# Second attention of a two-layer kernel: where VectorE writes the normalised rows, and how the first slots are ordered

## The edit

The rows of both norms are written one slot after their statistics, directly behind the subtraction of the maxima. The statistics of the inputs move to odd slots (for pair i + 3), those of the results to even slots (for pair i - 2), and GpSimd's powers move with them. The results reach TensorE's transposes one pair later (`LAG` = 3), so that one more turn of transposes, logits and copies stands behind the last slot, and three pairs instead of two are unrolled ahead of the loop. Ahead of the slots only pair 0 is combined and normalised; the first maximum, subtraction and sums of slot 0 then stand around the combination and the norm of pair 1.

```diff
+LAG = 3
@@ in_slots: the pairs ahead of the loop
-    for i in range(2):
+    for i in range(LAG):
         pair(i)
-    with engine.Fori(2, PAIRS - 4) as i:
+    with engine.Fori(LAG, PAIRS - 4) as i:
@@ GpSimd, slot1
                 if isinstance(b, int) and b == 0:
                     fetch_results(3, 0)
+                    root_inputs(2)
...
-                if s == 0 and between(i, 0, PAIRS - 3):
-                    root_inputs(i + 2)
-                if s == 1 and past(i, 1):
-                    root_results(i - 1)
+                if s == 0 and past(i, 2):
+                    root_results(i - 2)
+                if s == 1 and between(i, 0, PAIRS - 4):
+                    root_inputs(i + 3)
@@ VectorE, slot1
                 subtract_max1(b, s)
                 if isinstance(b, int) and b == 0:
+                    combine(1)
+                    input_statistics(1)
+                    norm_inputs(1).then_inc(c["xh"], 1)
+                    sums1(0, 0)
                     combine(2)
+                    input_statistics(2)
+                if s == 0 and between(i, 0, PAIRS - 3):
+                    normed = norm_inputs(i + 2)
+                    if isinstance(i, int) and i < 2:
+                        normed.then_inc(c["xh"], 1)
+                if s == 1 and past(i, 2):
+                    norm_results(i - 2).then_inc(c["xh"], 1)
                 if between(i, 0, PAIRS - 4):
                     combine_first(i + 3, s)
...
                 dve.drain()
-                if s == 0 and between(i, 0, PAIRS - 3):
-                    input_statistics(i + 2)
-                if s == 1 and past(i, 1):
-                    result_statistics(i - 1)
-                sums1(b, s)
-                if s == 0 and between(i, 0, PAIRS - 3):
-                    normed = norm_inputs(i + 2)
-                    if isinstance(i, int) and i == 0:
-                        normed.then_inc(c["xh"], 1)
-                if s == 1 and past(i, 1):
-                    norm_results(i - 1).then_inc(c["xh"], 1)
+                if s == 0 and past(i, 2):
+                    result_statistics(i - 2)
+                if s == 1 and between(i, 0, PAIRS - 4):
+                    input_statistics(i + 3)
+                if past(b, 1):
+                    sums1(b, s)
@@ VectorE, ahead of and behind the slots
-            for i in range(2):
-                combine(i)
-                input_statistics(i)
-                norm_inputs(i).then_inc(c["xh"], 1)
+            combine(0)
+            input_statistics(0)
+            norm_inputs(0).then_inc(c["xh"], 1)
             in_slots(dve, slot1)
             residual1(NB - 2)
+            dve.drain()
+            result_statistics(PAIRS - 2)
+            norm_results(PAIRS - 2).then_inc(c["xh"], 1)
             residual1(NB - 1)
@@ TensorE, behind the slots (ScalarE's copies follow the same order)
             turn_rows1(PAIRS + 1, inputs=False)
-            router_logits1(PAIRS - 2)
-            pe.wait_ge(c["rl_moved"], PAIRS - 1)
+            router_logits1(PAIRS - LAG)
+            pe.wait_ge(c["rl_moved"], PAIRS - LAG + 1)
             transpose_probs1(NB - 1, 1, 0)
             transpose_probs1(NB - 1, 1, 1)
             attend1(NB - 1, 1)
+            turn_rows1(PAIRS + 2, inputs=False)
             project1(NB - 1)
-            turn_rows1(PAIRS + 2, inputs=False)
+            router_logits1(PAIRS - 2)
+            pe.wait_ge(c["rl_moved"], PAIRS - 1)
+            turn_rows1(PAIRS + 3, inputs=False)
             router_logits1(PAIRS - 1)
```

More of the change, by code:

```diff
@@ L343, in _ @@
             with sp.Fori(0, PAIRS) as i:
-                sp.wait_ge(c["xh"], i + 4)
+                sp.wait_ge(c["xh"], i + LAG + 2)
                 sp.dma_start(rows_all[:, bass.ds(2 * i, 2), :], xf[:, :, :]).then_inc(c["stored"], 16)
@@ L512, in slot1 @@
                     fetch_results(i + 4, 0)
-                if s == 0 and between(i, 0, PAIRS - 3):
-                    root_inputs(i + 2)
-                if s == 1 and past(i, 1):
-                    root_results(i - 1)
+                if s == 0 and past(i, 2):
+                    root_results(i - 2)
+                if s == 1 and between(i, 0, PAIRS - 4):
+                    root_inputs(i + 3)
             in_slots(pool, slot1)
             normalise1(NB - 1, 1)
+            root_results(PAIRS - 2)
             root_results(PAIRS - 1)
@@ L682, in keep_xT @@
             def keep_xT(i):
-                act.wait_ge(c["xt_moved"], i + 4)
+                act.wait_ge(c["xt_moved"], i + LAG + 2)
                 nc.scalar.copy(xT_all[:, bass.ds(i * 2 * P, 2 * P)], xfT).then_inc(c["xt_kept"], 1)
@@ L723, in slot1 @@
                 if s == 0:
-                    if between(i, 0, PAIRS - 2) or past(i, 2):
-                        move_xT1(i + 1, inputs=between(i, 0, PAIRS - 2), results=past(i, 2))
+                    if between(i, 0, PAIRS - 2) or past(i, LAG):
+                        move_xT1(i + 1, inputs=between(i, 0, PAIRS - 2), results=past(i, LAG))
                     if between(i, 0, PAIRS - 2):
@@ L728, in slot1 @@
                 else:
-                    if past(i, 2):
-                        act.wait_ge(c["rl"], i - 1)
+                    if past(i, LAG):
+                        act.wait_ge(c["rl"], i - LAG + 1)
                     if between(i, 0, PAIRS - 2):
                         move_q1(i + 1)
-                    if past(i, 2):
-                        move_logits1(i - 2)
+                    if past(i, LAG):
+                        move_logits1(i - LAG)
                 move_v1(b, s)
@@ L740, in slot1 @@
                     move_pT1(b - 1, 2)
-                if s == 1 and past(i, 2):
-                    keep_xT(i - 2)
+                if s == 1 and past(i, LAG):
+                    keep_xT(i - LAG)
                 if past(b, 1):
@@ L752, in _ @@
             move_xT1(PAIRS + 1, inputs=False)
-            keep_xT(PAIRS - 2)
-            move_logits1(PAIRS - 2)
+            keep_xT(PAIRS - LAG)
+            move_logits1(PAIRS - LAG)
             for g in range(4):
@@ L757, in _ @@
             move_oT1(NB - 1)
[L758 to L761, removed]
+            for i in (PAIRS - 2, PAIRS - 1):
+                act.wait_ge(c["xt_kept"], i)
+                move_xT1(i + LAG + 1, inputs=False)
+                keep_xT(i)
+                move_logits1(i)
             act.wait_ge(L1.step, 1)
@@ L1070, in norm_results @@
                 dve.wait_ge(c["rstd_f"], i + 1)
-                free = [(c["xt"], i + 3)]
+                free = [(c["xt"], i + LAG + 1)]
                 if past(i, 1):
@@ L1504, in router_logits1 @@
             def router_logits1(i):
-                pe.wait_ge(c["xt_moved"], i + 4)
+                pe.wait_ge(c["xt_moved"], i + LAG + 2)
                 for s in range(2):
@@ L1513, in slot1 @@
                 if s == 0:
-                    if between(i, 0, PAIRS - 2) or past(i, 2):
-                        turn_rows1(i + 1, inputs=between(i, 0, PAIRS - 2), results=past(i, 2))
+                    if between(i, 0, PAIRS - 2) or past(i, LAG):
+                        turn_rows1(i + 1, inputs=between(i, 0, PAIRS - 2), results=past(i, LAG))
                     if between(i, 0, PAIRS - 2):
@@ L1520, in slot1 @@
                         queries1(i + 1)
-                    if past(i, 2):
-                        router_logits1(i - 2)
+                    if past(i, LAG):
+                        router_logits1(i - LAG)
                 values1(i, s)
@@ L1532, in slot1 @@
                         pe.wait_ge(c["q_moved"], i + 2)
-                    if past(i, 2):
-                        pe.wait_ge(c["rl_moved"], i - 1)
+                    if past(i, LAG):
+                        pe.wait_ge(c["rl_moved"], i - LAG + 1)
                 pe.wait_ge(c["v_moved"], b + 1)
```

## The computation

```python
x = x + L0_xattn(layernorm(x), ctx)          # 16 heads of 64
x = x + L0_ffn(layernorm(x))                 # 8 experts, the best two of each row
x = x + L1_xattn(layernorm(x), ctx, mask)    # 16 heads of 8, the change acts here
x = x + L1_ffn(layernorm(x))                 # 16 experts, the best one, and a shared one

def layernorm(x, eps=1e-5):
    return (x - mean(x)) / sqrt(var(x) + eps)
def L1_xattn(Q, K, V, mask):                 # K = V = ctx
    q, k, v = heads(Q @ Wq.T + bq), heads(K @ Wk.T + bk), heads(V @ Wv.T + bv)
    scores = where(mask == 0, -inf, q @ k.T / sqrt(8))
    return merge(softmax(scores) @ v) @ Wo.T + bo
```

## Baseline

| | us |
|---|---|
| median of 3 runs | 1253.03 (1242.73 to 1255.93) |
| the profiled execution, its own time | 1252.91 |
| its span in the profile | 1250.8 |
| busy in the span: TensorE / VectorE / ScalarE / GpSimd | 1021.5 / 626.3 / 518.2 / 575.0 |
| 800 to 900 us: TensorE / VectorE / ScalarE / GpSimd | 89.19 / 87.96 / 49.75 / 65.71, granted clock 0.82 |
| 900 to 1000 us: the same | 87.84 / 90.58 / 52.08 / 68.30, granted clock 0.91 |
| the pair from 925.71 to 942.68 us: the same | 14.28 / 16.01 / 9.26 / 12.27, granted clock 1.00 |
| the pair from 889.74 to 908.66 us: the same | 15.79 / 16.07 / 8.50 / 11.18, granted clock 0.73 |

### One profiled run, no edit

One profiled execution on the slowest core, in us unless ns is written; L12 is line 12 of the kernel. 1 busy time (PEld: TensorE's weight loads), 2 busy tenths in 40 slices (PEclk: granted clock), 3 DMA queues, 4 the chain that ended last, 5 costly groups with the idle time before them and its releaser, 6 DMA issues.

```text
span 1250.8 us, 23965 instructions
## 1 busy us (share of the span) xinstructions
PE 1021.5 (82%) x7922; PEld 775.3 (62%) x7922; DVE 626.3 (50%) x1263; ACT 518.2 (41%) x1076; POOL 575.0 (46%) x723
## 2 busy tenths in 40 slices
PE   6999999999999810059999993489888889896994
PEld 5677677777777610059999991256555555454863
DVE  4565556655565350012222222498899898461222
ACT  2555655555555400024434431245455456421530
POOL 0212122222212127755555545476677664276556
PEclk9999999999999855579999995588899899798998
DMA  9900000000000001111111111300000000001424
GB/s 343 307 9 4 4 4 8 4 4 4 8 4 4 5 17 52 51 45 52 50 42 50 42 35 34 139 23 23 23 21 25 17 18 9 10 28 57 127 82 111
DMA packets 67972, 59.30 MB, mean 47 GB/s; under 512 B 6176, under 2 KB 62752, under 8 KB 67552
## 3 DMA queue, kind: packets, MB, share of 16 engines
q1 hardware_dynamic: 61792, 46.23, 11.5%
q0 software_dynamic: 6144, 12.60, 3.2%
HBM read 30.49 MB, written 24.12 MB: 44 GB/s over the span
## 4 chain that ended last, share of the span: by engine, by line
PE 60%; POOL 14%; DVE 9%; issue 9%; ACT 3%; DMA 3%; POOLq 1%; DVEq 1%; SPq 0%; ACTq 0%
PE ps L1391 11%; POOL xrows L403 7%; PE ps L1251 6%; PE ps L1214 6%; PE ps L1404 5%; PE ps L1242 5%; PE ps L1231 5%; PE ps L1277 5%; PE ps L1219 4%; PE ps L1477 3%; POOL ew L535 2%; POOL oT L479 2%; PE ps L1483 2%; DVE smax L1082 1%; DVE sc L1084 1%
## 5 line engine op out<-in xcount | busy, mean ns | idle before, releaser
L369 POOL TENSOR_TENSOR sc<-sc,rinv 128x616 f32<-128x616 f32 x64 | 76.5, 1216 | 294.7 <-DVE rinv L845 294.7
L1021 DVE TENSOR_TENSOR kbd<-ps,qT 128x512 f32<-128x512 f32 (+1 forms) x96 | 60.0, 625 | 285.4 <-PE ps L1391 278.5
L1391 PE MATMUL ps<-qT,rows_all 128*128 128x128 f32 x1344 | 171.1, 280 | 4.2 <-ACT qT L630 2.7
L1391 PEld LDWEIGHTS ps<-qT,rows_all 128*128 128x128 f32 x1344 | 160.5, 195 | 9.5 <-ACT qT L630 7.8
L415 POOL COPY rows_all<-ew 128x1024 f32 (+1 forms) x120 | 92.8, 785 | 110.0 <-PE ps L1391 97.3
L570 ACT COPY pT<-ps 77x512 f32<-77x512 f32 x128 | 71.4, 582 | 114.7 <-PE ps L1242 114.7
L403 POOL DMA_INDIRECT xrows<-rows_all,l_place x96 | 92.8, 967 | 47.5 <-issue 28.8
L1383 PE MATMUL ps<-ident,sc 128*128 128x128 f32 x120 | 29.5, 279 | 103.1 <-DMA sc<-xrows 103.1
L1477 PE MATMUL ps<-ident,sc 128*77 128x128 f32 x512 | 86.6, 308 | 16.5 <-POOL sc L464 16.0
L673 ACT COPY pT<-ps 77x512 f32<-77x512 f32 x128 | 71.4, 578 | 50.5 <-PE ps L1477 49.9
L1404 PE MATMUL ps<-rows_all,kbd 128*128 128x128 f32 x672 | 90.9, 275 | 0.1
(11 more groups left out here) (181 smaller groups left out, 2051.3 us busy)
## 6 DMA issues: line engine op xcount, KB each, us to landing
sc<-xrows SPq DMA_DIRECT2D x30, 256.0 KB, 2.7
yrows<-sc SPq DMA_DIRECT2D x30, 256.0 KB, 2.2
ew<-in_ew SPq DMA_DIRECT2D x1, 6144.0 KB, 18.5
xrows<-zeros SPq DMA_DIRECT2D x1, 4608.0 KB, 17.8
rows_all<-xf SPq DMA_DIRECT2D x32, 128.0 KB, 2.0
xrows<-zeros SPq DMA_DIRECT2D x1, 3072.0 KB, 26.3
ew<-in_ew SPq DMA_DIRECT2D x1, 3072.0 KB, 10.4
out_x<-x_res SPq DMA_DIRECT2D x8, 256.0 KB, 3.4
```

Of the source, the lines that this page charges most:

```text
L369: nc.gpsimd.tensor_tensor(p, p, rinv[:, s, k * HALF_HEADS:(k + 1) * HALF_HEADS].unsqueeze(2) .broadcast_to([P, HALF_HEADS, SK]), ALU.mult) ...
L1391: mm = nc.tensor.matmul(ps[:, bank, o:o + P], step_in[:, s, at:at + P], xgT[:, s, k * P:(k + 1) * P], start=True, stop=True)
```

## A guess before measuring

VectorE was taken to bound the second attention, 16.0 of 17.0 us of an undisturbed pair. Savings of some 26 us over twelve pairs and 3 us at the start, less 1 us at the end, gave 28 us: 1225 us, range 1207 to 1244.

## On the chip

New time over old: 0.9704, so faster.

The changed kernel takes 1213.19 us (median of 4 runs, 1209.70 to 1214.88) against 1250.07 us (4 runs, 1242.73 to 1255.93): a ratio of 0.9704, 95% interval 0.9643 to 0.9765. Its profiled execution took 1214.54 us, its span is 1212.8 us, 38.0 us less than before.

A forecast was written before the change was run, and what follows sets the result against it.

The forecast's parts named there:

- the two pairs of writes: Second attention: normalising two tiles takes 0.60 us quiet, 1.51 (xf) and 2.46 us (xh) beside GpSimd's scaling; moving avoids it.
- VectorE would save about 2.8 us a pair: Second attention: VectorE alone would save 0.91 + 1.86 us, about 2.8 us a pair.
- the wait for the power: Second attention's norm writes: statistics and powers go a slot ahead, so this wait also goes; no separate size given.
- GpSimd would be the next limit: Second attention: two GpSimd slots without the keys wait, 14.5 us, plus context copies and small waits: about 15.8 us a pair.
- the average pair of 18.0 us: Twelve pairs before, 216.4 us, set against about 15.8 us a pair: 2.2 us times 12, some 26 us saved.
- The start: Before the slots: sums and a normalisation no longer follow the gather VectorE waited 9.96 us for; 3 us saved.
- The end: After the last slots: a longer tail of transposes and logits, mostly beside the last attention; 1 us lost.
- The strongest way to the other side: Every slot: late powers hold back residual and sums, TensorE's clock drops, pairs 19 us: 1265 us; slower by over 1% 0.06.

## Looking back

### Why the prediction was right, and where its sum was off

The main cause of the gain is that VectorE's norm writes are no longer held up by GpSimd's scaling of the probabilities. Between the maxima of slot 1 and slot 25, 12 pairs of sequences with one slot for each sequence, the writes took 48.5 us before and 15.7 us after, 32.8 us less, and this stretch went from 216.4 to 179.5 us. Two runs show it from both sides, against 1246.85 us for the kernel before beside them: with everything of the change but the place of the writes, the kernel took 1247.95 us, no gain; with the order of the kernel before and only another form of the write instruction, one that also puts out a sum of each row, it took 1212.02 us, the whole gain.

This agrees with the Trainium skill, page "SBUF — State Buffer", section "Who interferes with whom": VectorE's `tensor_scalar`, when it runs in a mode with two ports, takes the port pair that GpSimd uses, the later of the two blocks fully, and the form that also writes out its accumulator cannot enter such a mode. The runs agree in the lengths: before, the first write of a pair of `xf` (the rows for the router), which began ahead of the scaling, took 346 ns, and the second, an equal one, 1246 ns, until about the end of the first of the scaling's two instructions (1.2 us each); in the other form each took about 0.40 us beside the same scaling. No trace shows the ports or the mode itself.

Step by step:

- That the two pairs of writes, 0.60 us each where GpSimd is quiet, were stretched to 1.51 us (`xf`) and 2.46 us (`xh`, the rows for the queries) by the scaling beside them, and would shrink behind the subtraction: right. They took 0.69 and 0.59 us there.
- That VectorE would save about 2.8 us a pair: right. 32.8 us over 12 pairs are 2.7 us.
- That the wait for the power goes as well: it did go, but it shows nothing in the kernel's time. With the earlier statistics and powers kept and the writes put back there was no such wait and no gain. Where the other form kept the writes short, the ten pairs from slot 5 to slot 25 took 149.8 us in the old order and 146.1 us in the new one, about 0.4 us a pair; but from slot 1 to slot 5 the new order took 33.3 us against 30.2 us, which gave most of it back.
- That GpSimd would be the next limit and hold a pair at 15.8 us: this is the step that was wrong, and the term that was mis-sized. An undisturbed pair took 14.5 us, the average of the 12 was 14.95 us, so the stretch gave 36.9 us where 26 were forecast. The forecast itself had 14.5 us, as two of GpSimd's slots without the wait for the keys, and then added 1.3 us for the copies of the contexts and small waits, for which no row stood. In an undisturbed pair before, GpSimd's waits for other engines were 0.69 us for the keys, 0.90 us for VectorE's variances and 0.89 us for its inverses of the sums; 16.98 us less these 2.48 us is 14.50 us, and GpSimd's pair after was 14.49 us with none of them. As I read it, they came from engines that VectorE held back. Nor does the chain of waits name GpSimd as the limit: after, from slot 5 to slot 25, it holds no GpSimd instruction and runs mostly through TensorE, busy for 13.9 of the 14.5 us. GpSimd was close all the same: in four pairs (849.26 to 907.44) it waited only 0.4 us for other engines.
- That the average pair of 18.0 us can be put beside a forecast for one undisturbed pair (one with TensorE's granted clock at 1.00): it hid a second gain. Before, an undisturbed pair took 16.97 us and the average was 1.06 us above it, with pairs at a lower clock; after, the average is 0.45 us above 14.5 us. The difference, 0.61 us times 12, is 7.3 us of the 36.9. With it the granted clock went from 0.87 on average in the 12 pairs to 1.00 from slot 5 to slot 25; what the clock gave by itself was not tried.
- The start: 3 us were forecast. From the first normalisation to the maximum of slot 1 went 34.6 us before (763.32 to 797.92) and 32.1 us after (761.57 to 793.68): 2.5 us less. No run tried this part alone.
- The end: 1 us lost was forecast. From the last maximum to the first product of the shared experts went 22.86 us before and 24.71 us after: 1.85 us lost.
- The strongest way to the other side, powers too late behind the gathers: it did not come. GpSimd's powers ended ahead of the next scaling, and no write of a norm waited for one from slot 1 to the last slot; behind the slots two waited 0.81 us each.

### What to carry to other kernels

When an instruction takes longer in the steady state than in a quiet stretch, lay the other engines' timeline beside it: a fixed partner that starts at the same moment is a cause to test, and what it can cost is the partner's length (here 2.4 us) and not the instruction's (0.6 us). There are two cures, moving the instruction away from its partner or giving it a form that does not collide; here either one gave all of the gain (1213.19 and 1212.02 us), and both together gave no more (1214.74 us). The form as tried leaves out the multiplication by the power, so it shows the cause but is no finished kernel. And the waits of an engine that follows the bottleneck are not to be counted into what it can do at best: its own work, end to end, is the floor: 14.50 us from the trace before, 14.49 us measured for GpSimd. Several engines can stand close to such a floor at once: here the chain afterwards ran through TensorE, while GpSimd waited for almost nothing.

### What the runs showed that I had not expected

The form that also puts out a sum is a little slower than the plain one undisturbed (from the first of two writes to the next instruction 0.65 us, against 0.52 us for the plain pair, both behind the subtraction), but beside GpSimd's scaling it took the same 0.66 us, where the plain pair grew to 2.63 us.

Not every GpSimd instruction beside the writes held them up as the scaling did: in the changed kernel `xh` was written at 866.59 in 0.59 us, while GpSimd's masking of the keys ran from 866.10 for 0.70 us; `xf` at 873.64, beside a masking from 873.30 for 0.70 us, took 0.69 us. GpSimd's spans are rough, so whether the two truly overlapped stays open.
